# Loading the expert numbers of four tiles at once on TensorE, in the routed tile loop of an MoE layer

## The diff under test

Instead of one expert number per tile, TensorE reads those of up to U = 4 tiles in one go: those of tiles 0 to 3 ahead of the loop, and then those of h to h + 3 at the top of every fourth iteration, ahead of the wait and the up-projections of tile h. The read of number h + 1 in the middle of each iteration goes. The numbers read are the same.

```diff
-    NE, R = 5, 4
+    NE, R, U = 5, 4, 4
...
-        def expert_of(eng, h):
-            _, r = nc.values_load_multi_w_load_instructions(te[0:1, h:h + 1], engines=(mybir.EngineType.PE,), min_val=0, max_val=E - 1)
-            return r[0]
+        def experts_of(eng, h):
+            _, r = nc.values_load_multi_w_load_instructions(te[0:1, h:min(h + U, RT)], engines=(mybir.EngineType.PE,), min_val=0, max_val=E - 1)
+            return zip(range(h, min(h + U, RT)), r)
...
                 if v == EJ:
-                    expert[0] = expert_of(eng, 0)
+                    expert.update(experts_of(eng, 0))
...
             for h in range(RT + 2):
                 if h < RT:
+                    if h % U == 0 and h >= U:
+                        expert.update(experts_of(eng, h))
                     e, r = expert[h], h % 2
...
                     x.then_inc(t_up.sem)
-                if h + 1 < RT:
-                    expert[h + 1] = expert_of(eng, h + 1)
                 if h + 2 < RT:
                     turn_in(eng, h + 2)
```

## What the kernel has to compute

```python
def _L1_ffn_ref(x, w1s, w2s, w3s, W1, W2, W3, Wg):
    def geglu(x, w1, w2, w3):
        return jax.nn.gelu(x @ w1, approximate=False) * (x @ w2) @ w3
    xf = x.reshape(-1, C)
    shared = geglu(xf, w1s, w2s, w3s)
    logits = xf @ Wg
    idx = jnp.argmax(logits, axis=-1)
    final = jnp.zeros_like(xf)
    for e in range(N_EXPERTS):
        y = geglu(xf, W1[e], W2[e], W3[e])
        final = final + jnp.where((idx == e)[:, None], y, 0.0)
    return (shared + final).reshape(B, T, C)
...
x = x + 0.5 * _L1_ffn_ref(_layernorm(x, axis=-1), L1_ffn_w1s, L1_ffn_w2s, L1_ffn_w3s, L1_ffn_W1, L1_ffn_W2, L1_ffn_W3, L1_ffn_Wg)
x = x + _L1_attn_ref(_layernorm(x, axis=-1), L1_attn_Wqkv, L1_attn_bqkv, L1_attn_Wout, L1_attn_bout)
x = x + 0.5 * _L1_ffn_ref(_layernorm(x, axis=-1), L1_ffn_w1s, L1_ffn_w2s, L1_ffn_w3s, L1_ffn_W1, L1_ffn_W2, L1_ffn_W3, L1_ffn_Wg)
```

## The kernel as it stood

| | |
|---|---|
| time, median of 3 | 1897.47 us (1896.17 to 1899.69) |
| the profiled execution's own time | 1896.17 us |
| its span in the trace | 1894.1 us |
| TensorE busy | 1749.0 us (92%), 12105 matmuls |
| TensorE weight loads | 1502.9 us (79%) |
| VectorE busy | 1250.6 us (66%) |
| GpSimd busy | 1206.5 us (64%) |
| ScalarE busy | 1097.3 us (58%) |
| transposes of the first tile loop start | 1207.8 to 1317.9 us |
| transposes of the second tile loop start | 1749.0 to 1859.9 us |

### Its profile

One profiled execution on the slowest core, in us unless ns is written; L12 is line 12 of the kernel. 1 busy time (PEld: TensorE's weight loads), 2 busy tenths in 40 slices (PEclk: granted clock), 3 DMA queues, 4 the chain that ended last, 5 costly groups with the idle time before them and its releaser, 6 DMA issues. The chain is left out here.

```text
span 1894.1 us, 35636 instructions
## 1 busy us (share of the span) xinstructions
PE 1749.0 (92%) x12105; PEld 1502.9 (79%) x12105; DVE 1250.6 (66%) x2922; ACT 1097.3 (58%) x1929; POOL 1206.5 (64%) x1197
## 2 busy tenths in 40 slices
PE   7999898898989989988688999999899999999998
PEld 6878786787777867876567887888799999977887
DVE  2348788777797777879898436543476766656443
ACT  3466665666666656666565545344577776653442
POOL 3238787776877867869799625465555655544663
PEclk9999999999999999999899999999899999999999
DMA  5023333233323332323221401111554444201113
GB/s 147 1 70 115 94 99 110 76 108 95 92 93 98 97 98 96 95 85 92 78 93 62 141 17 41 38 48 43 155 172 143 123 120 146 77 21 38 47 48 104
DMA packets 120509, 166.66 MB, mean 88 GB/s; under 512 B 13814, under 2 KB 55756, under 8 KB 120332
## 3 DMA queue, kind: packets, MB, share of 16 engines
q1 hardware_dynamic: 113292, 148.79, 25.9%
q0 software_dynamic: 7040, 15.60, 2.6%
HBM read 114.14 MB, written 50.20 MB: 87 GB/s over the span
## 5 line engine op out<-in xcount | busy, mean ns | idle before, releaser
L789 POOL TENSOR_TENSOR db<-du_m,bt 128x512 f32<-128x512 f32 x256 | 329.1, 1286 | 148.0 <-DVE bank L794 147.6
L794 DVE TENSOR_TENSOR_SCAN bank<-bank,db 128x512 f32<-128x512 f32 x256 | 312.6, 1221 | 18.0 <-ACT bank L779 17.9
L820 POOL TENSOR_TENSOR y_m<-y_m,ph 128x512 f32<-128x512 f32 x240 | 312.9, 1304 | 0.4 <-DVE ph L809 0.4
L779 ACT ACTIVATE bank<-dt_m,a_neg 128x512 f32<-128x512 f32 x256 | 176.1, 688 | 84.8 <-DVE ph L809 78.8
L809 DVE TENSOR_TENSOR ph<-bank,ct 128x512 f32<-128x512 f32 x240 | 165.9, 691 | 10.1 <-POOL y_m L820 1.9
L1304 POOL TENSOR_TENSOR s_a<-s_a,mx_a 128x768 f32<-128x768 f32 x64 | 94.0, 1470 | 86.3 <-DVE mx_a L1387 86.2
L1418 PE MATMUL bank<-vb_a,pT_a 96*128 96x64 f32 x1024 | 121.5, 272 | 0.0
L1418 PEld LDWEIGHTS bank<-vb_a,pT_a 96*128 96x128 f32 x1024 | 119.4, 192 | 0.1
L359 PEld LDWEIGHTS bank<-dn,hf1b 128*128 128x128 f32 x680 | 91.1, 196 | 17.5 <-DVE x_all L418 7.8
L359 PEld LDWEIGHTS bank<-dn,hf2b 128*128 128x128 f32 x680 | 90.8, 195 | 16.3 <-DVE x_all L418 6.6
L359 PE MATMUL bank<-dn,hf1b 128*128 128x128 f32 x680 | 92.5, 280 | 8.0 <-DVE x_all L418 6.0
(11 more groups left out here) (463 smaller groups left out, 4862.8 us busy)
## 6 DMA issues: line engine op xcount, KB each, us to landing
bt<-bc_rows SPq DMA_DIRECT2D x128, 256.0 KB, 3.5
ct<-bc_rows SPq DMA_DIRECT2D x128, 256.0 KB, 3.4
sorted<-zero_row SPq DMA_DIRECT2D x64, 288.0 KB, 3.9
k_strips_a<-k_rows SPq DMA_DIRECT2D x32, 256.0 KB, 3.0
q_strips_a<-q_rows SPq DMA_DIRECT2D x32, 256.0 KB, 3.6
q_rows<-q_hi_a SPq DMA_DIRECT2D x16, 256.0 KB, 3.0
q_rows<-q_lo_a SPq DMA_DIRECT2D x16, 256.0 KB, 3.4
k_rows<-k_hi_a SPq DMA_DIRECT2D x16, 256.0 KB, 3.3
```

Of the source, the lines that this page charges most:

```text
L779: eng.activation(DH[J % 2][:], dt[s % 2][:, j % NH, :], ACT.Exp, scale=a_neg[:, j % NH, j // NH:j // NH + 1]).then_inc(da_done.sem)
L789: eng.tensor_tensor(db[J % RD][:], du[s % 2][:, j % NH, :], bt[N % RB][:], ALU.mult).then_inc(db_done.sem)
L794: eng.tensor_tensor_scan(DH[J % 2][:], DH[J % 2][:], db[J % RD][:], 0.0, ALU.mult, ALU.add).then_inc(hs_done.sem)
L820: eng.tensor_tensor(y[s % 2][:, j % NH, :], y[s % 2][:, j % NH, :], ph[J % RP][:], ALU.add).then_inc(ys_done.sem)
```

## On the chip

Change in run time: +0.63%.

The changed kernel takes 1910.2 us (median of 4 runs, 1908.29 to 1912.17) against 1898.14 us before in the same comparison: ratio 1.0063, 95% interval 1.0043 to 1.0084. It is 12 us slower, and outside the forecast range of 1894 to 1907 us.

What follows compares the result with a forecast made beforehand. The prediction took TensorE to bound the tile loops. From 1897.5 us it took off 1 us saved and added 2.7 us of stalls: 1899.2, so 1899 us, with a range of 1894 to 1907 us.

Steps and rivals of the forecast that it cites:

- TensorE sets the pace of the tile loops: Two loops over 39 routed tiles: TensorE busy 108.40 of 113 us, 2.83 us a tile, so added stalls lengthen the kernel.
- The single load of the kernel before cost nothing: Mid-tile load, hidden behind queued work: removing it saves 0 us in steady tiles, about 1 us over both loops.
- the rival that fewer loads would speed up the recovery from late gathers: After late gathers and at loop starts: most of 3.8 us waits per loop goes, 1892 us; chance of over 0.2% faster 0.18.
- The new place: Directly ahead of the matmuls needing the numbers: shorter cover, eight down-projection matmuls in 0.82 us, 0.10 us each instead of 0.23.
- the added term: Four-number loads ahead of the matmuls, nine per loop: half of 18 stall some 0.3 us, 2.7 us in all.

## Looking back

### Why the prediction was wrong

The main cause of the 12 us: each load of four expert numbers brings eight bounds instructions along. TensorE's instruction stream works through them in a row, directly ahead of the up-projections, where too few matmuls are queued to hide them. With these instructions left out and everything else as changed, the kernel took 1895.52 us, 0.9989 of the time before (0.9976 to 1.0002).

- **TensorE sets the pace of the tile loops, so a stall lands on the end: right in the main.** Of 14.0 us of added gaps, 11.7 us came out in the loops (7.1 and 4.6 us), and the kernel took 12 us more. The other 2.3 us are missing in the second loop, where the waits for late gathers became shorter; the prediction counted nothing for this.
- **The single load of the kernel before cost nothing, so hardly anything could be saved: right.** It was read from matmuls that followed at 0.23 us across the load. With four-number loads at the old place, behind the up-projections of the tile ahead, so with three loads in four gone and hardly a gap added, the kernel took 1897.08 us, 0.9994 of the time before (0.998 to 1.0009). This also speaks against the rival that fewer loads would speed up the recovery from late gathers and give 1892 us: the interval ends at 1894 us.
- **The new place, ahead of the up-projections and behind 0.8 us of down-projection matmuls, has less queued work to hide a load behind than the old one: right, but not enough by itself.** One number per load at that place, in every tile, took 1897.08 us, 0.9999 of the time before (0.9983 to 1.0015), with 3.5 us of small gaps in the trace of both loops.
- **The step that failed is the size of the added term.** The prediction put it at 0.3 us in half of the 18 loads, 2.7 us. In the trace of the changed kernel the time from a down-projection to the next up-projection grew at these loads by 14.0 us (the gaps): by 0.74 to 1.13 us at 14 of the 18, and by 0.05 to 0.20 us at the other four. The 0.3 us came from the spacing of matmuls, that is from the queued work behind which a load can hide; the thing to be hidden was never priced. A batch of four was treated as one load, but only the read is shared. The bounds instructions grow with the numbers, at an estimated 0.25 to 0.37 us each: at this place the mean gap was 0.3 us with two numbers per load, 0.8 with four and 2.3 with eight.

The Trainium skill, in "Perfetto Trace Analysis", section "Sequencer Loop", says that the sequencer pushes engine instructions into a queue and starts control instructions itself. The traces here agree: with a load of four numbers in the middle of a tile, the matmuls already queued went on at 0.24 us across it, and with the same load at the top the stall begins only once the queued matmuls are done.

Not settled: how far the stream can run ahead at each place was not measured, only that two bounds instructions nearly fit at the top and eight in the middle. Why the loads two tiles behind a late gather left almost no gap (0.05 to 0.20 us) was not tested. Nor was it found why the first traced execution of the changed kernel spanned 1950.7 us, when its timed executions took 1905 to 1920 us.

### What to carry to other kernels

When an engine's register work has no rows, its price can't be read from a trace in which it is hidden; look at what one call compiles to and count the instructions that grow with the size. Batching shares the read but not the per-number part, and it puts all of that in one place: spread over the tiles it was almost free, and in a lump it stalled the engine that bounds the loop. If a batch is wanted, put it behind the longest run of queued matmuls and well ahead of its first use, or leave out tests that the data makes needless.

### What the runs showed of the hardware

- A bounds test of a loaded number, two register instructions, takes an estimated 0.25 to 0.37 us of TensorE's instruction stream, from mean gaps of 0.3, 0.8 and 2.3 us with two, four and eight numbers per load. The read of four numbers by itself showed no gap over 0.1 us.
- A pause of TensorE can cost more than its length. With eight numbers per load, in two of the four loads of each loop, the tile behind a pause of 2.2 to 2.5 us ran with matmuls 0.42 us apart instead of 0.23, and a 6 us stretch around such a load had a granted clock of 0.72, part of it at 1.2 instead of 2.4 GHz: 1.6 us more for each such tile. The length of the pause alone did not decide it: at the other two loads of each loop, with pauses of 1.96 to 2.40 us, the clock stayed at 1.00. At four numbers per load, with pauses of up to 1.13 us, it stayed at 1.00 through both loops in one trace; in another, slower execution pauses of 0.8 and 1.6 us close together were once followed by a granted clock of 0.64 over 3 us.
- The profile can name an innocent engine for such a stall: 4.2 us of waits in the second loop are put down to a VectorE operation; in the tile looked at, that operation made the input of the next tile, and the input that the late matmul needed had been made over 3 us before.
